# A four-part block on one core: the quotient formed directly, x summed by TensorE, and an attention with an order of its own at its begin

## What was changed

In the first stage the numerator takes ctx weighted by the own exponential in place of the state's weight, so that the quotient is the result and no subtraction from ctx follows. TensorE adds x with the identity into the same PSUM bank, the halves are summed there by f32 matmuls in place of transpositions, ScalarE copies the sum to x1, and VectorE takes the statistics of the first four sequences from PSUM. The norm chain, z and the scaled row of the first sequence are computed ahead of the barrier; a second and third chain serve the rest. GpSimd fills the decay tile in place of ScalarE; all four staging buffers and the constants are shared by both stages, and later pieces are loaded when a buffer has been split. The attention's pipeline begins at it = 0; what the first sequence needs before is written out for each engine. Three identity products end the first stage on TensorE, two stand before the first projection. Declarations and renamings are left out.

```diff
+        a1 = [xn[:, HB * c:HB * (c + 1), :].rearrange("p b (i s) -> p (b i) s", s=P) for c in range(CB)]
+        stage = k.w_stage
...
                 sp.dma_start(k.ident[:, :], io["ident"]).then_inc(const_in, 16)
+                sp.dma_start(ctxT[:, :, :, :], io["ctxT"].rearrange("(cb p) b s -> p cb b s", p=P)).then_inc(ctx_in, 16)
                 for i in range(EARLY):
-                    load_chunk(sp, io, stage[i], i).then_inc(w_in[i], 16)
-                sp.dma_start(ctxT[:, :, :, :], io["ctxT"].rearrange("(cb p) b s -> p cb b s", p=P)).then_inc(ctx_in, 16)
-                sp.wait_ge(ctx_in, 16)
+                    load_chunk(sp, io, stage[i], i).then_inc(k.w_in[i], 16)
+                sp.dma_start(k.ln_w[:, :], io["ln_w"]).then_inc(k.consts_in, 16)
+                sp.dma_start(k.rope[:, :, :], io["rope"]).then_inc(k.consts_in, 16)
+                sp.dma_start(k.causal[:, :], io["causal"]).then_inc(k.consts_in, 16)
+                sp.wait_ge(k.w_in[EARLY - 1], 16)
                 sp.dma_start(k.x_slots.rearrange("(p r) c -> p (r c)", p=P), io["zeros"].rearrange("(p r) c -> p (r c)", p=P))\
                     .then_inc(k.slots_clear, 16)
+                for i in range(EARLY, EARLY + 2):
+                    sp.wait_ge(k.w_lo_done[i - STAGES], 1)
+                    load_chunk(sp, io, stage[i % STAGES], i).then_inc(k.w_in[i % STAGES], 16)
...
                 def round_w(i):
-                    act.wait_ge(w_in[i], 16)
-                    act.activation(k.w0_hi[i][:, :], stage[i][:, :], ACT.Copy).then_inc(w_hi_done, 1)
-                act.wait_ge(cols_in, 16)
-                for c in range(CB):
-                    act.activation(decay[c][:, :, 1:PAD], wkv_cols[:, 0:1, c:c + 1].to_broadcast([P, B, P]), ACT.Copy).then_inc(decay_done, 1)
+                    act.wait_ge(k.w_in[i], 16)
+                    act.activation(k.w_hi[i][:, :], stage[i][:, :], ACT.Copy).then_inc(k.w_hi_done, 1)
                 act.wait_ge(eps_set, 1)
...
                                        ACT.Identity, bias=wkv_cols[:, 2, ob:ob + 1]).then_inc(keys_out, 1)
+                for i in range(EARLY):
+                    round_w(i)
+                def x_out(j):
+                    act.activation(k.x1[:, 2 * j:2 * j + 2, :], y_ps[:, 2 * j:2 * j + 2, :], ACT.Copy).then_inc(x1_done, 1)
+                for j in (2, 3):
+                    act.wait_ge(y_done, j + 1)
+                    x_out(j)
+                for j in (0, 1):
+                    act.wait_ge(k.var_done, 2 * j + 2)
+                    x_out(j)
             @block.tensor
             def _(pe):
...
+                for b in range(B):
+                    pe.matmul(y_ps[:, b, :], k.ident[:, :], k.x1[:, b, :], start=(b % 2 == 0), stop=False, skip_group_check=True)
                 for c in range(CB):
                     pe.wait_ge(yT_done, c + 1)
                     for b in range(B):
-                        t = pe.transpose(y_ps[:, b, P * c:P * (c + 1)], a1[c][:, b, :], k.ident[:, :])
+                        t = pe.matmul(y_ps[:, b, P * c:P * (c + 1)], a1[c][:, b, :], k.ident[:, :], start=False,
+                                      stop=(c == CB - 1 and b % 2 == 1), skip_group_check=True)
                         if c == CB - 1 and b % 2:
                             t.then_inc(y_done, 1)
+                pe.wait_ge(keys_out, 4)
+                for i in range(3):
+                    pe.matmul(kT_ps[:, 0, 0:512], k.ident[:, :], ctxT[:, 0, 0:HB, :], start=True, stop=True)
             @block.gpsimd
             def _(pool):
+                pool.wait_ge(cols_in, 16)
+                for c in range(CB):
+                    pool.tensor_copy(decay[c][:, :, 1:PAD], wkv_cols[:, 0:1, c:c + 1].to_broadcast([P, B, P])).then_inc(decay_done, 1)
                 for c in range(CB):
                     for buf in (a2[c], e2[c], ev2[c]):
                         pool.memset(buf[:, :, 0:1], 0.0).then_inc(pads_set, 1)
+                pool.memset(k.power[:, :], -0.5).then_inc(k.power_set, 1)
+                pool.wait_ge(k.power_set, 1)
+                norm_chain(pool, k, 0)
             @block.vector
             def _(dve):
...
-                def weigh_state(c):
-                    dve.wait_ge(qscan_done, c + 1)
-                    dve.tensor_tensor(a1[c][:, :, :], qsum[c][:, :, 0:P], ctxT[:, c, :, :], ALU.mult).then_inc(ap_done, 1)
+                def weigh_own(c):
+                    dve.wait_ge(exp1_done, c + 1)
+                    dve.wait_ge(ctx_in, 16)
+                    dve.tensor_tensor(a1[c][:, :, :], e1[c][:, :, :], ctxT[:, c, :, :], ALU.mult).then_inc(ap_done, 1)
                 def numerator(c):
                     dve.wait_ge(ap_done, c + 1)
                     dve.wait_ge(pscan_done, c + 1)
-                    dve.tensor_tensor(a1[c][:, :, :], psum[c][:, :, 0:P], a1[c][:, :, :], ALU.subtract).then_inc(num_done, 1)
...
                     dve.wait_ge(rden_done, 2 * c + 2)
-                    dve.tensor_tensor(a1[c][:, :, :], a1[c][:, :, :], e1[c][:, :, :], ALU.mult).then_inc(quot_done, 1)
-                def add_value(c):
-                    dve.wait_ge(quot_done, c + 1)
-                    dve.tensor_tensor(a1[c][:, :, :], ctxT[:, c, :, :], a1[c][:, :, :], ALU.subtract).then_inc(yT_done, 1)
+                    dve.scalar_tensor_tensor(a1[c][:, :, :], a1[c][:, :, :], -1.0, e1[c][:, :, :], ALU.mult, ALU.mult).then_inc(yT_done, 1)
                 def split_w(i):
-                    dve.wait_ge(w_hi_done, i + 1)
-                    low(dve, k.w0_lo[i][:, :], stage[i][:, :], k.w0_hi[i][:, :]).then_inc(w_lo_done, 1)
+                    dve.wait_ge(k.w_hi_done, i + 1)
+                    low(dve, k.w_lo[i][:, :], stage[i][:, :], k.w_hi[i][:, :]).then_inc(k.w_lo_done[i], 1)
+                def statistics(bs):
+                    for b in bs:
+                        dve.bn_stats(k.stats[:, b, :], y_ps[:, b, :]).then_inc(k.stats_done, 1)
+                    for b in bs:
+                        dve.wait_ge(k.stats_done, b + 1)
+                        dve.bn_aggr(k.mean_var[:, b, :], k.stats[:, b, :]).then_inc(k.var_done, 1)
                 for c in range(CB):
                     q_scan(c)
+                    weigh_value(c)
+                    weigh_own(c)
+                    dve.wait_ge(ap_done, c + 1)
                     denominator(c)
-                    weigh_value(c)
                     p_scan(c)
-                    weigh_state(c)
                     numerator(c)
                 for c in range(CB):
                     residual(c)
                     refine(c)
                     divide(c)
-                    add_value(c)
-                for i in range(EARLY):
-                    split_w(i)
-                for j in range(4):
-                    dve.wait_ge(y_done, j + 1)
-                    dve.tensor_tensor(k.x1[:, 2 * j:2 * j + 2, :], k.x1[:, 2 * j:2 * j + 2, :], y_ps[:, 2 * j:2 * j + 2, :],
-                                      ALU.add).then_inc(x1_done, 1)
+                split_w(0)
+                dve.wait_ge(y_done, 1)
+                statistics((0,))
+                statistics((1,))
+                dve.wait_ge(y_done, 2)
+                statistics((2, 3))
+                split_w(1)
+                dve.wait_ge(k.norm_step, 2)
+                dve.wait_ge(x1_done, 3)
+                dve.tensor_scalar(k.z[:, 0, :], k.x1[:, 0, :], k.mean_var[:, 0, 0:1], k.rstd[:, 0:1],
+                                  ALU.subtract, ALU.mult).then_inc(k.z_done, 1)
+                dve.wait_ge(k.norm_step, 6)
+                dve.wait_ge(k.z_done, 1)
+                dve.tensor_scalar(k.hn[:, :], k.z[:, 0, :], k.rrms[:, 0:1], None, ALU.mult).then_inc(k.hn_done, 1)
 H0, KV0, HD0 = 16, 4, 128
 G0 = H0 // KV0
 WIDE = G0 * HD0
...
-EARLY = 3
+EARLY = 4
+NORMED = [(0, 1), (1, 4), (4, B)]
...
+def norm_chain(pool, k, n):
+    first, end = NORMED[n]
+    part = slice(first, end)
+    eps = k.eps[:, 0:1].to_broadcast([P, end - first])
+    pool.wait_ge(k.var_done, end)
+    steps = ((k.var_eps, k.mean_var[:, part, 1], eps, ALU.add), (k.rstd, k.var_eps[:, part], k.power[:, part], ALU.pow),
+             (k.mean_sq, k.mean_var[:, part, 1], k.rstd[:, part], ALU.mult), (k.mean_sq, k.mean_sq[:, part], k.rstd[:, part], ALU.mult),
+             (k.mean_sq, k.mean_sq[:, part], eps, ALU.add), (k.rrms, k.mean_sq[:, part], k.power[:, part], ALU.pow))
+    for i, (out, x, y, op) in enumerate(steps):
+        pool.tensor_tensor(out[:, part], x, y, op).then_inc(k.norm_step, 1)
+        pool.wait_ge(k.norm_step, len(steps) * n + i + 1)
...
-                def load(i):
-                    if i - STAGES >= EARLY:
-                        sp.wait_ge(w_lo_done[i - STAGES], 1)
+                for i in range(EARLY + 2, CHUNKS):
+                    sp.wait_ge(w_lo_done[i - STAGES], 1)
                     load_chunk(sp, io, stage[i % STAGES], i).then_inc(w_in[i % STAGES], 16)
-                load(EARLY)
```

(160 more changed lines are left out.)

23 lines of the change are left out of this document (4 added, 19 removed).

## What the kernel has to compute

```python
def _wkv(w, u, k, v):                      # k = layernorm(x), v = ctx
    def step(carry, kv_t):
        p, q, o = carry
        kt, vt = kv_t
        no = jnp.maximum(o, u + kt)
        A, E = jnp.exp(o - no), jnp.exp(u + kt - no)
        y = (A * p + E * vt) / (A * q + E)
        no2 = jnp.maximum(w + o, kt)
        A2, E2 = jnp.exp(w + o - no2), jnp.exp(kt - no2)
        return ((A2 * p + E2 * vt, A2 * q + E2, no2), y)
    ...
x = x + _wkv(...)                          # 8 x 128 x 256
# part 2: causal attention (16 query heads, 4 key heads of 128), then 8 experts
h = rmsnorm(layernorm(x), ln_w)
q, k, v = rope(h @ wq), rope(h @ wk), h @ wv
x = residual + softmax(causal(q k^T / sqrt(128))) v @ wo     # residual = layernorm(x)
...
# part 3: quantized cross attention; part 4: 32 experts
```

## Baseline

| | before |
|---|---|
| median of 3 runs | 900.84 us |
| the profiled execution | 900.74 us, span 898.7 us |
| granted TensorE clock, mean of the span | 0.912 |
| busy: PE, DVE, ACT, POOL | 734.1, 525.2, 384.2, 383.5 us |
| 15 to 30 us: PE, DVE, ACT busy; clock | 15.00, 14.09, 14.72 of 15.00; 1.00 |
| 30 to 46 us: PE, DVE busy; clock | 3.44, 15.73 of 16.00; 0.73 |
| 46 to 62 us: PE, DVE busy; clock | 3.91, 14.80 of 16.00; 0.50 |
| 62 to 70 us: PE, DVE, POOL busy; clock | 0.69, 5.86, 6.25 of 8.00; 0.50 |
| 70 to 100 us: PE, DVE, POOL busy; clock | 22.24, 17.60, 13.24 of 30.00; 0.86 |
| 100 to 140 us: PE, DVE, POOL busy; clock | 36.01, 31.57, 22.82 of 40.00; 1.00 |

### One profiled run, no edit

One profiled execution on the slowest core, in us unless ns is written; L12 is line 12 of the kernel. 1 busy time (PEld: TensorE's weight loads), 2 busy tenths in 40 slices (PEclk: granted clock), 3 DMA queues, 4 the chain that ended last, 5 costly groups with the idle time before them and its releaser, 6 DMA issues. The chain is left out here.

```text
span 898.7 us, 14279 instructions
## 1 busy us (share of the span) xinstructions
PE 734.1 (82%) x4535; PEld 634.2 (71%) x4535; DVE 525.2 (58%) x1482; ACT 384.2 (43%) x954; POOL 383.5 (43%) x351
## 2 busy tenths in 40 slices
PE   5426899999999614999999993498949879999996
PEld 4214788888888503888888883287838669988885
DVE  6986777676766392333333334599746687633434
ACT  6803555555555162333333331499834212122210
POOL 0014644344433368066965002655132167655452
PEclk9857999999999656999999998599969989999999
DMA  8123000000000651369973002100022195334401
GB/s 296 34 69 110 1 1 1 1 1 1 1 1 2 237 218 64 122 228 356 343 256 109 30 25 65 36 24 13 1 67 77 41 242 134 82 92 114 132 15 47
DMA packets 38166, 83.02 MB, mean 92 GB/s; under 512 B 6256, under 2 KB 18928, under 8 KB 38032
## 3 DMA queue, kind: packets, MB, share of 16 engines
q1 hardware_dynamic: 25072, 57.73, 20.5%
q0 software_dynamic: 5856, 17.96, 5.9%
q10 hardware_dynamic: 7168, 6.43, 2.3%
HBM read 75.81 MB, written 9.31 MB: 95 GB/s over the span
## 5 line engine op out<-in xcount | busy, mean ns | idle before, releaser
L85 POOL TENSOR_TENSOR e_h_lo<-e_hid,e_h_hi 128x512 fp32r<-128x512 f32 x48 | 67.4, 1404 | 89.6 <-DVE e_h_hi L1978 88.5
L1766 ACT ACTIVATE e_silu<-e_ring 128x512 f32<-128x512 f32 x48 | 28.7, 598 | 138.7 <-PE e_ring L94 138.7
L1906 DVE TENSOR_TENSOR e_gated<-e_ring,e_silu 128x512 f32<-128x512 f32 x48 | 33.2, 691 | 86.2 <-PE e_ring L94 84.1
L92 PE MATMUL e_ring<-e_yT_hi,e_w_hi 128*128 128x512 f32 x192 | 76.5, 398 | 5.6 <-DVE e_gated L1906 3.4
L680 POOL TENSOR_TENSOR probs_n<-probs,rinv 128x512 f32<-128x512 f32 x32 | 33.3, 1042 | 108.7 <-DVE rinv L752 108.7
L898 POOL TENSOR_TENSOR c_w_lo<-c_w_lo,c_w_hi 128x1024 fp32r<-128x1024 f32 (+2 forms) x36 | 74.9, 2118 | 2.2 <-DMA c_w_hi<-in_pack 2.1
L93 PE MATMUL e_ring<-e_yT_lo,e_w_hi 128*128 128x512 f32 x192 | 75.7, 394 | 0.0
L92 PE MATMUL gu_ps<-c_w_hi,xT_hi 128*128 x184 | 74.0, 402 | 1.9 <-DVE xT_lo L85 1.1
L94 PE MATMUL e_ring<-e_yT_hi,e_w_lo 128*128 128x512 f32 x192 | 75.2, 392 | 0.0
L1241 DVE TENSOR_TENSOR hid<-gu_ps,silu 128x256 f32<-128x256 f32 x92 | 35.8, 389 | 60.9 <-ACT silu L967 60.9
L94 PE MATMUL gu_ps<-c_w_hi,xT_lo 128*128 x184 | 68.2, 370 | 0.0
(11 more groups left out here) (317 smaller groups left out, 2271.7 us busy)
## 6 DMA issues: line engine op xcount, KB each, us to landing
c_w_lo<-in_pack SPq DMA_DIRECT2D x32, 512.0 KB, 6.3
c_w_hi<-in_pack POOLq DMA_DIRECT2D x20, 512.0 KB, 7.1
pack<-in_pack SPq DMA_DIRECT2D x24, 384.0 KB, 3.3
e_share<-c_rows SPq DMA_DIRECT2D x16, 384.0 KB, 4.8
e_share<-c_rows SPq DMA_DIRECT2D x16, 256.0 KB, 5.1
c_w_lo<-in_pack SPq DMA_DIRECT2D x8, 384.0 KB, 8.9
x_slots<-in_zeros SPq DMA_DIRECT2D x1, 2944.0 KB, 11.6
y_slots<-ys ACTq DMA_DIRECT2D x23, 128.0 KB, 1.8
```

Source lines behind the costliest of these rows:

```text
L85: return eng.tensor_tensor(out, x, high.bitcast(fp32), ALU.subtract)
L92: pe.matmul(out, sh, mh, start=first, stop=False, skip_group_check=True)
L1766: act.activation(silu[n % 2][:, :], bank(n, 0)[:, :], ACT.Silu).then_inc(silu_done, 1)
L1906: dve.tensor_tensor(gated[n % EARLY_HALVES][:, :], bank(n, 1)[:, :], silu[n % 2][:, :], ALU.mult).then_inc(gated_done, 1)
```

## Forecast, written ahead of the run

No engine saturated: VectorE's chain bounds the first stage's end, then short steps through all engines until the attention fills. A 14.5 us gain at the first turned probabilities, less about 3 us given back, nets about 12: 889 us, range 884 to 895.

## Measured

Run time went down by 1.3%.

The changed kernel takes 891.04 us (median of 4 runs, 889.67 to 892.99) against 902.59 us before (4 runs on the same chips): ratio 0.9869, 95% interval 0.9838 to 0.9901.

The account below looks back on a forecast made before the run.

Parts of the forecast that it names:

- a loss of the forecast size: First sequence of the attention: the last norm chain now stands inside it and gives back about 3 us of GpSimd.
- 4.9 us off VectorE: First stage: subtraction from the values, 1.22 us for each of two halves, and addition to x, 2.47 us, go.
- 1.5 us of earlier arrival: First stage: ScalarE freed of the copies at the start and reordered scan work bring about 1.5 us.
- The f32 products of the second half: End of first stage: take about twice the 1.97 us of eight transpositions, 2 us more; statistics start after two sequences.
- 18 us: First projection to first turned probabilities: own order and warmer TensorE take 18 us, not 22.9; 78.5, a gain of 14.5.
- The identity products: Ahead of the first projection: they leave TensorE warmer, part of the reckoned 18 us; no size of their own.
- The way to be slower: Last four weight pieces wait for staging buffers; ScalarE behind four loads loses 20.7 us, time 907 us; chance of slower 0.03.
- the later stages only shift: Behind the attention's start: later stages only shift, with the net gain of about 12 us.

## Review

### Why the prediction was right

The time, 891.04 us against the 889 us forecast, came out for the cause that was given, the shorter way to the attention's first probabilities. That it came out so near is in part luck: the first projection came 1.55 us earlier than forecast, the way behind it took 2.25 us longer, and a loss of the forecast size had another cause than the one named.

The main cause: the quotient formed directly, the norm work of the first four sequences done ahead of the stage's barrier, and the attention's own order carry the gain together. With all three put back and everything else of the change left on, the kernel took 903.68 us, 1.0011 times the kernel before (0.9991 to 1.0031); with the order alone put back it took 897.81 us, 0.9939 times (0.9916 to 0.9962). The changed kernel has 0.9869 (0.9838 to 0.9901). So the order gives 0.7%, and quotient and norm work give another 0.7% to a kernel with the old order. At the last residual, VectorE's last addition in the attention, the order put back alone cost 3.5 us, the quotient 0.7, the norm work -0.3, quotient and norm work 4.3, and all three 9.4 of 10.7 us.

- The first stage. The forecast took 4.9 us off VectorE (two subtractions, the addition to x) and 1.5 us of earlier arrival, and put the first transposition of the attention at 58 us and the first projection at 60.5. They came at 56.56 and 58.95: right, and a little small. VectorE's chain ahead of the second half's turn ended 4.28 us earlier, at 50.01 us. With the quotient alone put back it ended at 53.35, so the quotient is worth 3.34 us of this and earlier arrival 0.94. Two other kernels with the old quotient ended that chain at 54.65 and 53.50 us, before it was 54.29, so the 1.5 us of earlier arrival are not borne out. The f32 products of the second half were reckoned to take 2 us more than the transpositions, but the clock rose while they ran (0.79 from 50 to 52 us, before 0.50), and they were done 2.5 us behind VectorE's chain, before 2.0.
- From the first projection to the first turned probabilities (the first transposed softmax) 18 us were reckoned in place of 22.9; 20.25 were measured. This is the term that was mis-sized. TensorE ran at half clock (0.50) from 64.5 to 71 us; without the identity products, where the clock was full from 64 us on, the way took 18.39 us. The trace shows a second delay, which no run took out: VectorE's split of one weight piece took 3.45 us beside GpSimd's of another, where it takes 1.22 alone, and the first rotation stands behind it at 64.29.
- The identity products were counted as a help, to keep TensorE's clock up. In the traces that step failed: without them the first turned probabilities came at 77.20 in place of 79.20 us and the last residual 3.2 us earlier, in one profiled execution of each. The times do not tell the two apart: 888.62 and 891.04 us, 0.9840 and 0.9869 times the kernel before, with overlapping intervals. The clock held up by the products served projections that had slack, and fell in the wait behind.
- About 3 us were to be given back by GpSimd's last norm chain inside the first sequence. That step failed, and that 2.9 us were lost elsewhere is luck. The chain holds up GpSimd's next product by some 1.4 us (its input is ready at 108.90, and it starts at 110.39, right behind the chain), and from these turned probabilities to the next 7.86 us pass, before 7.02: 0.84 us.

```profile
108.72 0.18 DVE L800 RECIPROCAL rinv<-rsum 128x4 f32<-128x4 f32 x1 [0.72 <-ACT probs L546]
...
109.30 1.01 POOL L434 TENSOR_TENSOR b_rrms<-b_mean_sq,b_power 128x4 f32<-128x4 f32 x1
110.39 1.04 POOL L719 TENSOR_TENSOR probs_n<-probs,rinv 128x512 f32<-128x512 f32 x1
```

- The 2.9 us were lost in the first group, from the first turned probabilities to the second: 9.31 us in place of 6.40. There TensorE did two projections at half clock. In three kernels of the same order whose clock was full there (the quotient, the norm work, or both put back) the group took 6.62 to 6.65 us. With more identity products in both waits of the changed kernel the clock stayed full too and the last residual came 2.1 us earlier, though the products themselves held up the work.
- The way to be slower, ScalarE standing behind late weight pieces, did not come: between 69 and 77 us its waits end with TensorE or VectorE, none with a load:

```profile
69.44 0.60 ACT L534 ACTIVATE kT<-turn_ps 128x512 f32<-128x512 f32 x1 [10.32 <-PE turn_ps L631]
...
72.20 0.60 ACT L534 ACTIVATE qT<-turn_ps 128x512 f32<-128x512 f32 x1 [1.23 <-PE turn_ps L631]
...
74.04 0.60 ACT L534 ACTIVATE qT<-turn_ps 128x512 f32<-128x512 f32 x1 [0.29 <-PE turn_ps L631]
...
76.31 0.37 ACT L546 ACTIVATE probs<-s_ps,negmax 128x128 f32<-128x128 f32 x1 [0.24 <-DVE negmax L793]
```

So the net gain at the attention's end was 10.7 us where about 12 were forecast. That the later stages only shift was right as far as the medians tell, which lie 11.6 us apart; the two profiled spans lie only 7.5 us apart.

What stays open: how often the half-clock stretches fall as in the one profiled execution of each kernel. The four executions of the changed kernel had mean clocks of 0.919, 0.921, 0.924 and 0.924 and took 892.99, 892.41, 889.67 and 889.67 us, and the profiled one is the longest. Open too is how the gain is split between the three parts in a kernel whose clock does not fall at all, and what the own order gives against exactly the order of before: the kernels with the order put back had VectorE do more ahead of the first rotation than the kernel before did.

### What to carry to other kernels

A chain that crosses a stage boundary is best shortened on both sides at once: work that only needs the first results goes ahead of the barrier, and the first pass through a pipeline gets an order of its own. Judge a part of such a change by undoing it together with others too, since a wait that it leaves or removes can move the clock's slow stretch: the norm work put back alone cost 4.3 us at the first projection and nothing at the attention's end, where its trace had full clock in the first group. Work that keeps TensorE busy should stand, by these traces, in the wait directly ahead of the work that has no slack, and be no longer than that wait; products that were longer held up the work by some 2.5 us, and no run here has tried a length that just fits.

### What the runs showed of the hardware

Being busy early did not keep TensorE fast later: with products up to 58.7 us the clock was 0.50 from 64.5 to 71.3 us, without them from 57 to 63.8. In the changed kernel it fell at 64.5 us, in a wait of TensorE from 62 to 65.6, and at 81.6, in a wait from 79.9 to 82.6, and it was full again at 71.3 and 88.4 us, while TensorE worked. That it rises under work agrees with the Trainium skill, TensorE: Matmul & The Clock Gate, section "What's actually happening": "the default state is throttled, and activity releases the throttle."

VectorE's 128x1024 subtraction of two tiles took 3.45 us from 59.95 while GpSimd's ran from 59.50 to 62.32; behind GpSimd's end it needed 1.08 us more, close to the 1.22 us that it takes alone. The Trainium skill, SBUF — State Buffer, section "Who interferes with whom", says that a VectorE instruction with two inputs in SBUF contends with a GpSimd instruction that reads SBUF, that the shared pair of ports is an exclusive lock, and that the order of issue decides who is blocked; the trace agrees. At 53.13 us it went the other way: a GpSimd product of one column took 1.24 us, where the one before it took 0.19, while VectorE split a piece for 1.19 us.

One f32 pass of 512 columns, a row of the trace, took 0.44 us at the full clock (5.31 us for 12), while the projections' f32r passes follow each other every 0.23 us. An identity product in f32 makes two such rows, so it costs about 0.9 us of TensorE.
